# Second attention block: swapping the operands of the value product, in four column tiles

**Profile.** One profiled execution on the slowest core, in us unless ns is written; L12 is line 12 of the kernel. 1 busy time (PEld: TensorE's weight loads), 2 busy tenths in 40 slices (PEclk: granted clock), 3 DMA queues, 4 the chain that ended last, 5 costly groups with the idle time before them and its releaser, 6 DMA issues. The chain is left out here.

```text
span 1732.8 us, 37822 instructions
## 1 busy us (share of the span) xinstructions
PE 1444.4 (83%) x10678; PEld 1266.3 (73%) x10728; DVE 1188.2 (69%) x3675; ACT 1211.5 (70%) x3964; POOL 1032.9 (60%) x1226
## 2 busy tenths in 40 slices
PE   5887777631999999996899989899962499999998
PEld 4776666520888888985788778778751488988887
DVE  3787777762566666663788999999975266666665
ACT  3876666610788888883998888878840388888886
POOL 4648878776444444445465587787766444444444
PEclk9988888755999999996998888889965699999999
DMA  7100000032121222116200000000004112222221
GB/s 209 45 1 25 26 25 24 31 77 56 50 59 53 61 57 59 56 47 177 68 2 2 2 20 20 19 19 17 24 24 89 48 53 56 57 58 57 58 61 28
DMA packets 118316, 83.04 MB, mean 48 GB/s; under 512 B 23549, under 2 KB 109841, under 8 KB 118108
## 3 DMA queue, kind: packets, MB, share of 16 engines
q1 hardware_dynamic: 95964, 44.43, 10.3%
q0 software_dynamic: 18112, 34.27, 6.1%
q10 hardware_dynamic: 4032, 1.91, 0.7%
HBM read 42.43 MB, written 41.63 MB: 49 GB/s over the span
## 5 line engine op out<-in xcount | busy, mean ns | idle before, releaser
L854 ACT ACTIVATE hh<-bank,weights 128x128 f32<-128x128 f32 x1240 | 353.6, 368 | 134.9 <-PE bank L687 134.9
L700 PE MATMUL bank<-weights,hh 128*128 128x128 f32 x2480 | 360.7, 289 | 0.0
L687 PE MATMUL bank<-xsT,weights 128*128 128x128 f32 x2480 | 331.6, 278 | 0.0
L700 PEld LDWEIGHTS bank<-weights,hh 128*128 128x128 f32 x2480 | 301.5, 192 | 37.4 <-issue 0.4
L453 POOL DMA_INDIRECT rows_by_pair<-X,idx_rows x256 | 261.8, 1023 | 85.8 <-issue 84.9
L687 PEld LDWEIGHTS bank<-xsT,weights 128*128 128x128 f32 x2480 | 305.5, 194 | 0.0
L475 POOL DMA_INDIRECT out_dram<-yo,xs x155 | 167.8, 1082 | 200.6 <-DVE yo L1162 176.6
L475 POOL DMA_INDIRECT between_blocks<-yo,xs x155 | 170.4, 1099 | 186.2 <-DVE yo L1162 176.6
L846 ACT ACTIVATE weights<-experts 128x578 f32 x310 | 217.2, 701 | 53.2 <-issue 53.2
L757 ACT ACTIVATE ps<-es,negm 128x128 f32<-128x128 f32 x640 | 248.9, 404 | 0.1
L1149 DVE TENSOR_SCALAR xsn<-xs 128x128 f32<-128x128 f32 x310 | 113.1, 365 | 190.4 <-issue 158.4
(11 more groups left out here) (159 smaller groups left out, 2712.6 us busy)
## 6 DMA issues: line engine op xcount, KB each, us to landing
xs<-rows_by_pair SPq DMA_DIRECT2D x310, 66.5 KB
X<-in_x_dram SPq DMA_DIRECT2D x32, 256.0 KB, 4.1
X<-between_blocks SPq DMA_DIRECT2D x32, 256.0 KB, 4.0
experts<-in_L_ffn_W_dram SPq DMA_DIRECT2D x32, 128.0 KB, 2.4
rows_by_pair<-X,idx_rows POOLq DMA_INDIRECT x256, 2.4
between_blocks<-yo,xs POOLq DMA_INDIRECT x155
out_dram<-yo,xs POOLq DMA_INDIRECT x155
rows_by_pair<-no_row SPq DMA_DIRECT2D x29, 66.5 KB
```

The costliest lines, as they stand in the source:

```text
L687: mm = pe.matmul(HH_[k][:, c * P:(c + 1) * P], wst[k][:, c // 2, (c % 2) * P:(c % 2 + 1) * P], xsT[k % 2][:, :], start=True, stop=True)
L700: mm = pe.matmul(y, hh[k % 2][:, 2 * e + c, :], wst[k][:, e, SECOND + c * P:SECOND + (c + 1) * P], start=False, stop=(e == c == 1))
L854: ins = act.activation(hh[k % 2][:, c, :], HH_[k][:, c * P:(c + 1) * P], func, bias=wst[k][:, c // 2, HID + c % 2:HID + c % 2 + 1])
```

**Starting point.**

| | before |
|---|---|
| median of 3 runs | 1728.83 us (1726.56 to 1733.02) |
| profiled execution, its own time | 1734.63 us, span 1732.8 us |
| busy over the span: TensorE, VectorE, ScalarE | 1444.4, 1188.2, 1211.5 us |
| 960 to 1200 us, VectorE waiting for TensorE's ranks (L1047) | 5.0 us |
| 960 to 1200 us, VectorE waiting for TensorE's logits (L981) | 1.6 us |
| 960 to 1200 us, VectorE waiting for TensorE's scores (L915) | 1.0 us |
| granted TensorE clock, 1040 to 1120 us | 0.89 |

**Reference program.**

```python
Wh = jnp.einsum('bnf,hfd->bhnd', x, W)                 # 4 heads, 32 features each
e = leaky_relu(ei[:, :, :, None] + ej[:, :, None, :])  # per graph and head, 128 x 128
att = softmax(where(adj > 0, e, MASK_VAL), axis=-1)
h = jnp.einsum('bhij,bhjd->bhid', att, Wh)             # the value product
h = h.transpose(0, 2, 1, 3).reshape(B, N, H * hs)
x = x + elu(h)
```

**Change tried.** For l = 1 the operands of the value product change places: the 32 value columns of a head are stationary and the turned tile moves, so the result comes out turned, with features on the partitions. Head i writes the partitions 32i to 32i+31 of bank `O_[0]`, one column tile of the array each. ScalarE copies the bank of a group to `oT` once a step, at the end of u = 3; TensorE turns its four tiles back into `O_[1]` in u = 0 of the next step; and VectorE weighs from there. The inversion of the row sums waits for the exponentials instead of for the product. The first attention computes as before.

```diff
--- before.py
+++ after.py
@@ -123,6 +123,7 @@
         pT = two("pT", [P, 4 * P])
         rowsum = [sb(f"rowsum{k}", [P, QG * max(HEADS)]) for k in range(4)]
         rinv = sb("rinv", [P, QG * max(HEADS)])
+        oT = two("oT", [P, QG * P])
         hp = two("hp", [P, QG * P])
         mn = two("mn", [P, QG * P])
         ex = two("ex", [P, QG * P])
@@ -211,6 +212,7 @@
         xsn_done, staged, xsT_done, xsT_copied = sem("xsn_done"), sem("staged"), sem("xsT_done"), sem("xsT_copied")
         hh_done, act_done, y_done, ya_done, yo_done = sem("hh_done"), sem("act_done"), sem("y_done"), sem("ya_done"), sem("yo_done")
         y_out = [sem(f"y_out{k}") for k in range(4)]
+        oT_copied, turned_back = sem("oT_copied"), sem("turned_back")
         base_reset, placing = sem("base_reset"), sem("placing")
         sums_done, sums_copied, split = sem("sums_done"), sem("sums_copied"), sem("split")
         partsT_done, partsT_copied = sem("partsT_done"), sem("partsT_copied")
@@ -583,16 +585,30 @@
                     k = ph % 2 if l == 0 else u % 2
                     if u == 0:
                         pe.wait_ge(h_copied, G + 1)
-                        wait(pe, hp_done, G - 1)
+                        if l:
+                            wait(pe, oT_copied, q)
+                        else:
+                            wait(pe, hp_done, G - 1)
                     pe.wait_ge(pT_copied, n + 1)
                     for i in range(4):
                         p_i = pT[k][:, i * P:(i + 1) * P]
                         if l == 0:
                             c = slice(i * P, (i + 1) * P)
+                            mm = pe.matmul(O_[ph % 2][:, c], p_i, hsb[ph][:, c], start=True, stop=True)
                         else:
+                            rows = slice(i * hs, (i + 1) * hs)
                             c = slice(u * P + i * hs, u * P + (i + 1) * hs)
-                        mm = pe.matmul(O_[ph % 2][:, c], p_i, hsb[ph][:, c], start=True, stop=True)
+                            mm = pe.matmul(O_[0][rows, u * P:(u + 1) * P], hsb[ph][:, c], p_i, start=True, stop=True)
                     mm.then_inc(o_done, 1)
+
+                def turn_back(t, j):
+                    if not there(t, 5, NQ):
+                        return
+                    pe.wait_ge(hp_done, NQ + t - 5)
+                    pe.wait_ge(oT_copied, t - 4)
+                    for g in range(QG):
+                        mm = pe.transpose(O_[1][:, g * P:(g + 1) * P], oT[(j - 1) % 2][:, g * P:(g + 1) * P], ident[:, :])
+                    mm.then_inc(turned_back, 1)
 
                 def transposes2(t, j):
                     if not there(t, 6, NQ):
@@ -650,6 +666,7 @@
                                 scores(t, j, u)
                             turn(t, j, u)
                             if u == 0:
+                                turn_back(t, j)
                                 transposes2(*late[0:2])
                                 ranks(*late)
                             elif u == 1:
@@ -766,6 +783,11 @@
                         act.wait_ge(pT_done, n + 1)
                         act.activation(pT[k][:, :], PT_[:, :], ACT.Copy).then_inc(pT_copied, 1)
 
+                def copy_oT(t, j):
+                    if there(t, 4, NQ):
+                        act.wait_ge(o_done, NQ + (t - 3) * QG)
+                        act.activation(oT[j % 2][:, :], O_[0][:, :], ACT.Copy).then_inc(oT_copied, 1)
+
                 def negated_min(t, j):
 
                     if there(t, 4, NQ):
@@ -823,6 +845,7 @@
                                 exp_neg(*late[0:2])
                                 copy_partsT(t, j)
                             else:
+                                copy_oT(t, j)
                                 copy_sums(t, j)
                                 copy_h(t, j)
                                 exp_logits(*late)
@@ -936,7 +959,7 @@
                 def invert_sums(t, j):
                     if not there(t, 4, NQ):
                         return
-                    dve.wait_ge(o_done, t - 3 if l == 0 else NQ + (t - 3) * QG)
+                    dve.wait_ge(p_done, t - 3 if l == 0 else NQ + (t - 3) * QG)
                     dve.reciprocal(rinv[:, 0:QG * H], rowsum[j][:, 0:QG * H]).then_inc(rinv_done, 1)
 
                 def weigh(t, j):
@@ -945,8 +968,9 @@
                     G = l * NQ + t - 4
                     k = j % 2
                     dve.wait_ge(rinv_done, G + 1)
+                    dve.wait_ge(turned_back, t - 3) if l else dve.wait_ge(o_done, t - 3)
                     dve.tensor_tensor(hp[k][:, :].rearrange("p (b c) -> p b c", b=QG * H),
-                                      O_[j % 2][:, :].rearrange("p (b c) -> p b c", b=QG * H),
+                                      O_[1 if l else j % 2][:, :].rearrange("p (b c) -> p b c", b=QG * H),
                                       each(rinv[:, 0:QG * H], P // H), ALU.mult).then_inc(hp_done, 1)
                     if l:
                         dve.wait_ge(hp_done, G + 1)
```

**Predicted.** VectorE was taken to set the pace in the second attention; 0 to 16 us of new VectorE wait over 32 steps, less a few regained, made about +4 us: 1733 us, range 1718 to 1749.

**Effect.** New time over old: 1.0145, so slower.

The changed kernel took 1755.33 us (median of 4 runs, 1751.66 to 1757.25) against 1729.94 us for the kernel before beside it: ratio 1.0145, 95% interval 1.0119 to 1.0171. It is 25 us slower. The time lies above the forecast range.

A forecast was written before the change was run, and what follows sets the result against it.

The forecast's parts named there:

- VectorE sets the pace, and a relief of TensorE brings little: Second attention: VectorE busy 74.83 of 80 us, TensorE 72.96; at most the few microseconds that VectorE waits come back.
- the column tiles would halve a unit's products: Second attention, TensorE: 1.60 us per unit at the low clock falls to about half, saving 2 to 3 us a step.
- The new work: Each step of the second attention: four turns back on TensorE, 1.06 us, and one ScalarE 128x512 copy, 0.57 us.
- the first mix would start about 2.2 us late: Start of a step: the mix needs the copy of oT, ready near 1080.6, so TensorE is about 2.2 us later.
- the shorter mix and ScalarE's idle time would give most of this back: Second attention: of the lateness, only 0 to 0.5 us of new VectorE wait remains in each of 32 steps.
- VectorE's own work stays: Second attention: VectorE's own work was to stay as before, with no time added for it.
- The case for a gain: Shorter mixes remove VectorE's waits for rel, ranks and scores, some 10 us in 240: about 1717 us; faster by over 0.5%: 0.20.

**Why the prediction was wrong.**

**The main cause.** The product of all groups goes to one bank, so the first mix of a step (the first product of a new group) waits for ScalarE's copy `oT` of the group before, and that copy stands at the end of ScalarE's last turn, u = 3. With two banks by turns, so that this wait is gone and all the work stays, the kernel takes 1735.46 us instead of 1755.33 (ratio to before 1.0021 instead of 1.0145); with the copy moved ahead of the rectification in u = 3 it takes 1728.80 us (0.9983). A wait at that place, put alone into the kernel before, costs 2.0% (1766.44 us).

**That VectorE sets the pace, and a relief of TensorE brings little: right.** With the swapped product alone, no copy and no turning back, the kernel takes 1725.61 us, 0.4% less than before, though TensorE's products became much shorter. One reading under it was off: VectorE's gaps were called mostly the small ones between instructions, but of its 5.2 us of idle time from 1040 to 1120 us, 4.4 us are waits, 3.4 of them for the ranks.

**That the column tiles would halve a unit's products: right in kind.** At the low clock a unit's products took 1.60 us before and 0.66 us after; at the full clock 0.98 and 0.43. The new work was priced by a like turn of the kernel before, 1.06 us, and a like copy, 0.57 us; the turn back took 1.06 us in the traced step and the copy of oT 0.59 us.

**That the first mix would start about 2.2 us late: right.** It waited 58.1 us in 30 steps, 1.94 us each.

**That the shorter mix and ScalarE's idle time would give most of this back: this step failed.** The forecast allowed 0 to 0.5 us of new VectorE wait in each of 32 steps, 0 to 16 us, and took off a few that VectorE would regain, which made +4 us. The weighing waited 26.2 us, 0.97 us in each of 27 steps. The other waits shrank by 15 us, more than the few; with the swapped product alone they shrank by 9.5 us (36.6 to 27.1), so some of the 15 may only be VectorE coming later. Net, VectorE waited 11.4 us longer instead of 4. What the shorter mix gives back, 0.94 us at the low clock, is under half of the 1.94 us. In the traced step, after the 2.09 us of idleness TensorE's granted clock was 0.50 for about six microseconds, and scores, turn and turn back, all ahead of the weighing, ran at that level. ScalarE's idle time lay before its rectification, and the copy stood behind it, so this idle time did not bring the copy forward.

**That VectorE's own work stays: this step failed too.** Its instructions stayed, but they took 9.4 us more, a term that the forecast put at nothing. The net new waiting alone, 11.4 us, would have left the time inside the range of 1718 to 1749 us; the two together, 20.8 us, lead just above it. The groups of 850 to 1320 us, before and then after:

```profile
L962 DVE SCALAR_TENSOR_TENSOR hp<-hp,X 128x512 f32<-128x512 f32 x31 | 24.5, 791 | 0.0
...
L953 DVE TENSOR_SCALAR mn<-hp 128x512 f32<-128x512 f32 x31 | 13.9, 449 | 1.1
```

```profile
L986 DVE SCALAR_TENSOR_TENSOR hp<-hp,X 128x512 f32<-128x512 f32 x31 | 36.5, 1177 | 0.0
...
L977 DVE TENSOR_SCALAR mn<-hp 128x512 f32<-128x512 f32 x31 | 21.8, 704 | 1.1
```

The two grew by 12.0 and 7.9 us, and two others shrank by 7.7 us (L1012 and L1039 of after, 15.6 us before, 7.9 us after). With the copy moved ahead they are back:

```profile
L987 DVE SCALAR_TENSOR_TENSOR hp<-hp,X 128x512 f32<-128x512 f32 x31 | 24.1, 777 | 0.0
...
L978 DVE TENSOR_SCALAR mn<-hp 128x512 f32<-128x512 f32 x31 | 14.0, 452 | 1.1
```

So the added instructions by themselves do not bring it. Nor does it need the delay: with two banks, where the first mix does not wait, `mn<-hp` is back at 433 ns on average but `hp<-hp,X` still takes 1055 ns, and VectorE's work is 5.0 us longer than before (423.25 us). It is a matter of where VectorE's instruction falls in time; the last section shows against what.

**The case for a gain.** The prediction's other way, that the shorter mixes would take away VectorE's waits for rel, ranks and scores, was to give 1717 us. That sum does not come out of its rows: the three are 8.7 us in 240 us (2.7, 5.0 and 1.0), which over the 435 us of the stage is 16 us, or 1713 us. The swapped product alone took 1725.61 us.

**What is not separated.** The forecast saw the new order and put +4 us on it; it measured +25 us, of which the traces show 21. How much of this is the wait itself and how much the low clock that follows it is open: no run had the one without the other. The Trainium skill (TensorEngine Tiling (Array Packing), section PSUM Bottleneck) says that after a fourfold speedup of TensorE the copy out of the accumulation banks may become the bottleneck. Here the products became 2.3 to 2.4 times shorter, and it was not the copy's 0.59 us that cost, which did no harm in idle time, but its place in ScalarE's order.

**What to carry to other kernels.**

When a change adds a copy between two engines, find out which later instruction of the producing engine has to wait for it, and put the copy where the copying engine idles, ahead of its next long job; here the kernel took 1755.33 us with the copy at the end of ScalarE's last turn and 1728.80 us with the same copy at the start of that turn. A wait on an engine with slack is not free if it comes at the head of that engine's busiest passage: follow it forward to the first instruction that the pace-setting engine needs, with the clock that the engine has after idling (0.50 here, after 2.09 us). A second bank removes the same wait at no cost in instructions (1735.46 us); the two remedies together were not run.

**What the runs showed of the hardware.**

The length of a VectorE instruction that reads two tiles in the on-chip memory SBUF depends on what GpSimd does at its start. In the kernel after, VectorE and then GpSimd:

```profile
1083.21 1.53 DVE L986 SCALAR_TENSOR_TENSOR hp<-hp,X 128x512 f32<-128x512 f32 x1
```

```profile
1083.15 1.04 POOL L410 TENSOR_TENSOR xn<-xn,mv 128x512 f32<-128x512 f32 x1
```

The GpSimd instruction began 0.06 us sooner and ended at 1084.19; VectorE's ended at 1084.74, 0.55 us later. With the copy moved ahead the same instruction (L987) began at 1068.66, near the end of one GpSimd instruction, and took 0.68 us, while the next one of GpSimd took 1.39 us. The Trainium skill (SBUF — State Buffer, section Who interferes with whom) states that such a VectorE instruction and a GpSimd one that reads the same memory exclude each other, and that the order in which they start decides who waits; these rows agree. So does the whole stage: in five traces (before, after, two banks, the copy moved ahead, the wait alone) this instruction ran 155 times from 850 to 1340 us, and each of the 60 that took over 0.70 us began while a GpSimd TENSOR_TENSOR ran and ended 0.54 to 0.56 us after it. Such long ones were 8 of 31 before, 19 after, 15 with two banks, 5 with the copy moved ahead and 13 with the wait alone. A change of order elsewhere can therefore lengthen VectorE's work by shifting it against GpSimd's; no run moved GpSimd's work alone.
